# Graph attention with the self features computed turned, as the stationary operand of the logits

**Profile.** The page is one execution under the profiler, slowest core; times in us unless marked ns, Lnnn a source line. Parts: engine busy times, 40 slices in busy tenths (PEclk is TensorE's granted clock), DMA queues, the critical chain, the costliest instruction groups (busy, mean ns, idle before and its releaser), DMA issues.

```text
span 347.2 us, 6542 instructions
## 1 busy us (share of the span) xinstructions
PE 336.4 (97%) x2098; PEld 302.5 (87%) x2098; DVE 292.9 (84%) x535; ACT 132.7 (38%) x295; POOL 77.9 (22%) x115
## 2 busy tenths in 40 slices
PE   4999999999999999999999999999999999999996
PEld 3877767989998999899989998999899989998895
DVE  6876974989798989898989888988898889888782
ACT  5886446422423332333333333333333333333321
POOL 8100002112222222222222222222222222222200
PEclk9999999999999999999999999999999999999999
DMA  7997060042225322442144224422442245130201
GB/s 237 366 328 275 1 245 9 14 135 93 91 68 190 122 93 69 173 134 91 60 169 146 78 73 166 149 68 83 162 146 61 98 150 161 63 123 13 80 32 60
DMA packets 22090, 42.30 MB, mean 122 GB/s; under 512 B 4115, under 2 KB 4115, under 8 KB 22076
## 3 DMA queue, kind: packets, MB, share of 16 engines
q1 hardware_dynamic: 22076, 42.12, 35.9%
HBM read 33.53 MB, written 8.39 MB: 121 GB/s over the span
## 4 chain that ended last, share of the span: by engine, by line
PE 59%; DVE 27%; issue 5%; ACT 5%; DMA 2%; DVEq 1%; ACTq 0%; SPq 0%
PE outP L307 25%; PE lgP L307 23%; DVE cond L720 7%; PE auxP L307 4%; PE trP L493 4%; DVE m_sb L742 4%; DVE mx L749 3%; DVE w L770 3%; DVE m_sb L751 3%; PE trP L307 3%; ACT rs_junk L554 2%; ACT xh L551 2%; DVE m_sb L786 2%; DVE vb L708 1%; DMA xT_sb<-in_wqT 1%
## 5 line engine op out<-in xcount | busy, mean ns | idle before, releaser
L904 POOL TENSOR_TENSOR xl<-xT_sb,xh 128x512 fp32r<-128x512 f32 x32 | 41.3, 1291 | 234.5 <-ACT xh L551 234.5
L626 ACT ACTIVATE m_sb<-trP 128x512 f32<-128x512 f32 x32 | 19.1, 598 | 122.3 <-PE trP L493 122.3
L307 PE MATMUL lgP<-g_hi,xh 128*128 (+1 forms) x256 | 61.0, 320 | 0.4 <-DVE m_sb L742 0.3
L307 PE MATMUL lgP<-g_hi,xl 128*128 (+1 forms) x256 | 58.4, 310 | 0.0
L307 PE MATMUL lgP<-g_lo,xh 128*128 (+1 forms) x256 | 58.2, 309 | 0.0
L307 PE MATMUL outP<-ws_hi,xh 128*128 128x512 f32 x128 | 52.8, 412 | 0.0
L307 PE MATMUL outP<-ws_lo,xh 128*128 128x512 f32 x128 | 50.2, 392 | 0.0
L307 PE MATMUL outP<-ws_hi,xl 128*128 128x512 f32 x128 | 50.2, 392 | 0.0
L307 PEld LDWEIGHTS outP<-vblk,m_sb 128*128 128x128 f32 x384 | 47.7, 192 | 2.4
L617 ACT ACTIVATE m_sb<-m_sb 128x640 f32<-128x640 f32 x32 | 23.6, 739 | 63.0 <-DVE m_sb L751 35.2
L307 PE MATMUL outP<-vblk,m_sb 128*128 (+2 forms) x384 | 45.4, 268 | 0.0
(11 more groups left out here) (168 smaller groups left out, 517.7 us busy)
## 6 DMA issues: line engine op xcount, KB each, us to landing
xT_sb<-in_xT SPq DMA_DIRECT2D x32, 256.0 KB, 2.9
x_sb<-in_x SPq DMA_DIRECT2D x32, 256.0 KB, 2.8
out<-m_sb SPq DMA_DIRECT2D x32, 256.0 KB, 2.0
adj_sb<-in_adj SPq DMA_DIRECT2D x8, 880.0 KB, 4.5
xT_sb<-in_wqT SPq DMA_DIRECT2D x6, 256.0 KB, 4.7
xT_sb<-in_wselfT SPq DMA_DIRECT2D x4, 256.0 KB, 4.4
x_sb<-in_wselfT SPq DMA_DIRECT2D x4, 256.0 KB, 4.8
x_sb<-in_wkT SPq DMA_DIRECT2D x4, 256.0 KB, 3.9
```

The source lines that it names most:

```text
L307: return nc.tensor.matmul(o, a, b, start=start, stop=stop, skip_group_check=True)
L626: nc.scalar.activation(wT[:, 0:4 * P], trP[:, 0, :], ACT.Copy).then_inc(tr_copied, 1)
L904: nc.gpsimd.tensor_tensor(xl[:, s, :, :], xT_sb[:, s, :, :], xh[:, s, :, :].bitcast(F32), ALU.subtract).then_inc(xl_ready, 1)
```

**Starting point.**

| what | value |
|---|---|
| measured, median of 3 runs | 349.28 us (349.06 to 349.63) |
| profiled execution, span | 347.2 us |
| TensorE matmuls busy | 336.4 us, 97%, 2098 instructions |
| VectorE busy | 292.9 us, 84% |
| ScalarE busy | 132.7 us, 38% |
| GpSimd busy | 77.9 us, 22% |
| granted TensorE clock | 9 tenths or more in all 40 slices |
| chain that ended last | TensorE 59%, VectorE 27%, ScalarE 5% |

**Reference program.**

```python
vcq = concat([v, q_exp], -1)           # q_exp: q, or 0 where the row of v sums to 0
self_feat = vcq @ W_self.T + b_self
output = self_feat
for d in range(2):
    A = (adj if d == 0 else swap(adj))[:, :, :20, :]
    cond, vb = A.sum(-1), A @ w_bias + b_bias
    kv = self_feat[:, :20]
    qh = (self_feat @ Wq[d].T + bq[d]).reshape(B, N, 16, 32)
    kh = (kv @ Wk[d].T + bk[d]).reshape(B, 20, 16, 32)
    aff = einsum('bnhd,bmhd->bnhm', qh, kh) / sqrt(32)
    w = softmax(where(cond > 0, aff, -9e15) + vb)          # over the 20
    out_t = einsum('bnhm,bmf->bnhf', w, kv)
    output = output + einsum('bnhf,hgf->bnhg', out_t, Wout[d]) + bout[d]
return v + relu(output)
```

**Modification.** The self features are computed first, in groups of 256 rows, with W_self as the stationary operand, so that they stand turned in PSUM (features on the partitions). ScalarE and VectorE split them into `sh` and `sl`, which are the stationary operand of the logits in the place of `x`; the product of Wq and W_self falls away. The softmax weights stand 64 columns to a head and are turned two heads at a time; the values are added into the PSUM banks of the self features by fp32 matmuls of 42 rows and 32 columns, from partition 0 or 64, and the output is stored turned and turned back on the host. `x` comes in both layouts as before. The sum of the labels moves to GpSimd, the edge rows are turned by matmuls of their own, the key and value weights are used unsplit in fp32, and all loops are unrolled. The core of the diff:

```diff
-            def fold_w(d, c):
...
-                passes(foldP[n % 4], [(wq_hi[d][:, f, cs], wq_lo[d][:, f, cs], w1_hi[:, f, :], w1_lo[:, f, :])
-                                      for f in range(KC)]).then_inc(m_done, 1)
...
-                        o, a = foldP[n % 4], m_sb[:, d * KC + c, ic * P:(ic + 1) * P]
...
+                    o = foldP[n % 4][:, 0:HC * B * DM].rearrange("p (h b n) -> p h b n", h=HC, b=B)
+                    last = mm(o[:, :, :, d * NG:(d + 1) * NG], wq_raw[:, d, c, ic * P:(ic + 1) * P],
+                              keyblk[:, d * KC + c, :, :, :], d == 0, d == 1)
...
+            def consts(b):
+                free(pe, gc_ready, 2 * b)
+                for e in range(2):
+                    o = sP[1][0:VK, e, 0:HALF]
+                    for c in range(KC):
+                        for m in (t_hi, t_lo):
+                            mm(o, cst2[:, c, b, :], m[:, b, c, e * HALF:(e + 1) * HALF], c == 0 and m is t_hi, False)
+                    for r in range(2):
+                        for d in range(ND):
+                            last = mm(o.rearrange("p (h r n) -> p h r n", h=HC, r=2)[:, :, r, d * NG:(d + 1) * NG],
+                                      bq_st[:, d * KC + 2 * r + e, :], keyblk[:, d * KC + 2 * r + e, :, b, :],
+                                      False, r == 1 and d == 1)
+                    last.then_inc(gc_done, 1)
+            def value_rows():
+                pe.wait_ge(gc_ready, 2 * B)
+                for d in range(ND):
+                    pe.wait_ge(wo_in[d], 16)
+                    for c in range(KC):
+                        last = mm(sP[1][0:N20, d, :], s20T[:, c, :], wo_raw[:, d, c, :], c == 0, c == KC - 1)
+                    last.then_inc(v_done, 1)
...
-            def self_rows(i, k):
...
-                for c in range(KC):
-                    for a, g in ((xh, ws_hi), (xh, ws_lo), (xl, ws_hi)):
-                        last = mm(outP[k % 2][:, :], a[:, s, c, :], g[:, c, :],
-                                  c == 0 and a is xh and g is ws_hi, False)
...
-            def values(i, k, b):
...
-                    last = mm(outP[k % 2][:, e * BF:e * BF + n], wT[:, e * P:(e + 1) * P],
-                              vblk[:, b, e * BF:e * BF + n], False, e == NB - 1)
-                last.then_inc(pv_done, 1)
...
+            def self_rows(g, r):
+                pe.wait_ge(xh_ready, g + 1)
+                pe.wait_ge(xl_ready, g + 1)
+                free(pe, fin_ready, 2 * (g - 2) + r + 1)
+                for e in range(2):
+                    c = 2 * r + e
+                    cs = slice(c * P, (c + 1) * P)
+                    o = sP[g % 2][:, r, e * SN:(e + 1) * SN]
+                    for k in range(KC):
+                        mm(o, w1_hi[:, k, cs], xh[:, k, :], e == 0 and k == 0, False)
+                        mm(o, w1_hi[:, k, cs], xl[:, k, :], False, False)
+                        last = mm(o, w1_lo[:, k, cs], xh[:, k, :], False, k == KC - 1)
+                last.then_inc(s_done, 1)
+            def logits(t, first, end):
+                g, k, b = t // 2, t % 2, t // 2 // SPB
+                ns = slice(k * P, (k + 1) * P)
+                if first == 0:
+                    free(pe, masked, t)
+                for c in range(first, end):
+                    pe.wait_ge(sh_ready, 2 * g + c // 2 + 1)
+                    pe.wait_ge(sl_ready, 2 * g + c // 2 + 1)
+                    for a, m in ((sh, t_hi), (sh, t_lo), (sl, t_hi)):
+                        for h in range(2):
+                            mm(lgP[:, h, 0:HALF], a[:, c, ns], m[:, b, c, h * HALF:(h + 1) * HALF],
+                               c == 0 and a is sh and m is t_hi, False)
...
+            def turned(t):
+                pe.wait_ge(wz_ready, t + 1)
+                pe.wait_ge(w_ready, t + 1)
+                free(pe, wT_ready, 2 * t)
+                for e in range(NBLK):
+                    last = nc.tensor.transpose(trP[0:WR, e // 4, e % 4 * P:(e % 4 + 1) * P],
+                                               w_flat[t % 2][:, 2 * e * WB:2 * e * WB + WR], ident[:, :])
+                last.then_inc(tr_done, 1)
+            def values(g):
+                b = g // SPB
+                pe.wait_ge(wT_ready, 4 * (g + 1))
+                pe.wait_ge(vt_in, 16 * VT_DMAS)
+                for e in range(NBLK):
+                    for r in range(2):
+                        rs = slice(r * WB, r * WB + WK)
+                        last = mm(sP[g % 2][e % 4 * DH:(e % 4 + 1) * DH, r, e // 4 * SN:(e // 4 + 1) * SN],
+                                  vt[rs, b, e * DH:(e + 1) * DH], wT[rs, e, :], False, True)
+                last.then_inc(pv_done, 1)
...
+            for g in range(NSG):
+                logits(2 * g, 0, KC)
+                if g == 0:
+                    consts(1)
+                edges(2 * g)
+                if g >= 1:
+                    turned(2 * g - 1)
+                logits(2 * g + 1, 0, 2)
+                if g >= 1:
+                    values(g - 1)
+                else:
+                    value_rows()
+                logits(2 * g + 1, 2, KC)
+                edges(2 * g + 1)
+                if g + 1 < NSG:
+                    if g == 0:
+                        pe.wait_ge(v_ready, ND)
+                    self_rows(g + 1, 0)
+                turned(2 * g)
+                if g + 1 < NSG:
+                    self_rows(g + 1, 1)
+                    turn_edges(g + 1)
+            turned(NT - 1)
+            values(NSG - 1)
...
+            def self_hi(g, r):
+                act.wait_ge(s_done, 2 * g + r + 1)
+                free(act, lg_done, 2 * g)
+                nc.scalar.activation(sh[:, 2 * r:2 * r + 2, :], sP[g % 2][:, r, :].rearrange("p (c n) -> p c n", c=2),
+                                     ACT.Copy).then_inc(sh_ready, 1)
+            def weights_out(t):
+                act.wait_ge(tr_done, t + 1)
+                free(act, pv_done, t // 2)
+                for e in range(2):
+                    nc.scalar.activation(wT[0:WR, 4 * e:4 * e + 4, t % 2 * P:(t % 2 + 1) * P],
+                                         trP[0:WR, e, :].rearrange("p (e n) -> p e n", n=P), ACT.Copy)\
+                        .then_inc(wT_ready, 1)
...
+            def self_lo(g, r):
+                dve.wait_ge(sh_ready, 2 * g + r + 1)
+                nc.vector.tensor_tensor(sl[:, 2 * r:2 * r + 2, :], sP[g % 2][:, r, :].rearrange("p (c n) -> p c n", c=2),
+                                        sh[:, 2 * r:2 * r + 2, :].bitcast(F32), ALU.subtract).then_inc(sl_ready, 1)
...
+            def finish(g):
+                dve.wait_ge(pv_done, g + 1)
+                free(dve, stored[g % 2], 32 * (g // 2))
+                for r in range(2):
+                    nc.vector.scalar_tensor_tensor(outb[:, g % 2, r, :].rearrange("p (c n) -> p c n", c=2),
+                                                   sP[g % 2][:, r, :].rearrange("p (c n) -> p c n", c=2),
+                                                   0.0, xT_sb[g % 3][:, 2 * r:2 * r + 2, :],
+                                                   ALU.max, ALU.add).then_inc(fin_ready, 1)
+            for g in range(NSG):
+                n = g // 2 + 1
+                more = n < NGR
+                shift(2 * g)
+                if more:
+                    edge_bias(n, *((0, 3) if g % 2 == 0 else (6, 9)))
+                if g >= 1:
+                    finish(g - 1)
+                weigh(2 * g)
+                shift(2 * g + 1)
+                if g + 1 < NSG:
+                    self_lo(g + 1, 0)
+                if more and g % 2 == 1:
+                    edge_bias(n, 9, L)
+                    edge_rows(n)
+                if g + 1 < NSG:
+                    row_flags(g + 1)
+                weigh(2 * g + 1)
+                if more and g % 2 == 0:
+                    edge_bias(n, 3, 6)
+                if g + 1 < NSG:
+                    self_lo(g + 1, 1)
+                if more and g % 2 == 1:
+                    edge_cap(n)
+            finish(NSG - 1)
...
+            def conditions(n):
+                pool.wait_ge(adj_in, 16 * (n + 1))
+                nc.gpsimd.tensor_tensor(sum5[:, :, :, :], adj_sb[:, :, 0:5, :], adj_sb[:, :, 5:10, :], ALU.add)\
+                    .then_inc(cond_step, 1)
...
-    return r.results[0]["out"].reshape(B, n, F)
+    return r.results[0]["out"].transpose(0, 3, 2, 1).reshape(B, n, F)
```

More of the change, by code:

```diff
@@ L39 @@
 KC = F // P
+HC = P // DH
+N20 = B * NG
+NV = N20 + B
+SN = 256
 TPG = 4
[L41 to L50, removed]
+WB = 64
+WK = DM + 2
+WR = WB + WK
+NBLK = H // 2
+CR = 96
+CN = 4
+VK = CR + 2 * CN
 NEG = -9000000000000000.0
@@ new lines, in build @@
+        t_lo = sb("t_lo", [P, B, KC, HM], F32R)
+        rep = sb("rep", [P, B, HM], F32R)
+        vt = sb("vt", [P, B, NBLK * DH])
+        area_a = sb("area_a", [P, 2 * KC * F])
+        w1_raw = area_a[:, 0:KC * F].rearrange("p (c n) -> p c n", c=KC)
```

(237 more changed lines are left out.)

830 lines of the change are left out of this document (280 added, 550 removed).

**Outcome.** New time over old: 1.017, so slower.

The changed kernel took 355.74 us (354.51 to 356.03, median of 4 runs), the kernel before beside it 349.45 us; the ratio is 1.017, with a 95% interval of 1.0139 to 1.0201. It is slower by 6.3 us. The profiled executions differ by the same 6.3 us (353.5 us after, 347.2 us before).

The account below looks back on a forecast made before the run. TensorE was taken to bound the loop, busy 99 of 100 us, VectorE close behind. 349 - 19 (start) + 12 (constants, value rows, tail) + 24 (15 longer turns) = 366 us, lowered to 358 us for better overlap; range 336 to 378.

Parts of the forecast that it names:

- The sum behind it: Whole kernel: 349 - 19 (start) + 12 (constants, value rows, tail) + 24 (15 turns at +1.6 us) = 366 us.
- a better overlap: Whole kernel: some of the overlap may be better than summed, so 366 us was lowered to 358 us.
- the values in the loop: Loop: 32 fp32 passes of 256 columns, about 0.22 us each, two overlapping: 3.5 us per 256 rows for 2.8 before.
- the start: Before the loop: weight product and most splits go, first logits at about 45 us for 64.1, 19 us saved.
- the logits would wait for VectorE: Loop: logits wait for VectorE's subtraction and its finish for the values, so TensorE's longer turn is not hidden.
- The named way to the other side: Loop: four or more array tiles at once, values about 1.7 us, turn 17.4 us; faster overall had 0.36.
- the 19.1 us assumed: TensorE's turn of 256 rows in the loop: forecast at 17.5 + 0.3 + 0.7 + 0.7 = 19.2 us, +1.6 us per turn.
- The constants and value rows: Work set against the start's saving: about 9 us of the 19 us saved comes back.
- The tail: End of the kernel: a longer tail returns 3 us of the start's saving.
- The self features at 0.12 us a matmul: Loop, per 256 rows: 48 matmuls of 256 columns for 24 of 512, 5.8 us for 5.5.
- two VectorE subtractions of 0.69 us: Loop: VectorE gains two of about 0.68 us per 256 rows, loses a 3.5 us reduce per 512: a small gain.
- The 340 us that went with the other side: Whole kernel: about 340 us if four or more array tiles run at once; faster overall had 0.36.

**Why the time was right, and the sum behind it was not.**

The prediction was 358 us, in a range from 336 to 378, with slower the likelier; 355.74 us was measured, 6.3 us slower than before. The sum behind it, 366 us before it was moved towards a better overlap, was off in two large terms with opposite signs: the values in the loop cost far less than priced and the start saved far less. That the two nearly cancel, and that the forecast was moved down by about what was left, is luck.

- **Main cause of the outcome.** The start saved 6.8 us where 19 were forecast, and the first turn gave back 11.9. TensorE ran at half clock (0.50) from 25.0 to 45.5 us, through the short key matmuls and the first folds; the 64 key passes took 13.7 us. With 24 wide matmuls added among the short ones the clock stayed at 1.00, the keys took 6.6 us of their own, and the kernel took 351.06 us, 4.7 us less in spite of about 6.6 us of added work. By the stages (7.1 us in the keys, 2.1 in the folds, 0.5 in four transposes) the half clock cost about 10 us, more than the 6.3 us by which the kernel is slower.
- **Second cause, in the loop.** VectorE is held by GpSimd: the edge cap (160 values on each partition that mask the logits of four tiles) took 2.40 us beside a GpSimd subtraction of 2.40 us, and 0.33 us without it. With GpSimd idle in the loop (the low part of `x` and the label sums kept from the first group) the kernel took 349.58 us, and a turn of 256 rows 16.95 us for 17.38. Either cause removed alone leaves the kernel above or level with the one before; both removed gave 346.05 us, a ratio of 0.987 (0.9822 to 0.9919). The Trainium skill, "SBUF — State Buffer", section "Who interferes with whom", says that a VectorE instruction with two SBUF inputs contends with a GpSimd instruction that reads SBUF, and that the later one waits for the whole of the earlier; the trace agrees, the cap ended 0.18 us after the subtraction. The prediction held only that the logits would wait for VectorE, and had no term for GpSimd.
- **The values, the step that failed in the loop.** They were priced at 3.5 us per 256 rows, on the ground that both passes of one fp32 product use the same part of the array, so that only two run at once. The 32 passes took 1.02 us. The price of one pass, 0.22 us, holds up (the value rows took 7.06 / 16 = 0.44 us for twice the columns), so about seven ran at a time; the 16 products stand in eight parts of the array, two halves of its rows by four groups of 32 columns, and the forecast counted the two halves alone. The Trainium skill, "TensorEngine Tiling (Array Packing)", section "Key Properties", states that tiles run in parallel, and the trace agrees with these 1.02 us. The values before had been taken at 2.8 us and were 2.5 us by the starts. With both put right the sum for TensorE's turn is 17.5 + 0.3 + 0.7 - 1.5 = 17.0 us, the 16.95 us measured with GpSimd idle; the GpSimd holds put 0.43 us back. The named way to the other side, four or more parts at once and a turn of 17.4 us, came with the turn of 17.38 us, its number in part by luck, since the values were below the 1.7 us named and the holds were not in it. Against the 19.1 us assumed it is 1.7 us less, 26 us in 15 turns.
- **The start, the step that failed on the other side.** First logits were expected at 45 us, 19 us earlier; they came at 57.3 us, 6.8 us earlier. The sum took every short matmul at full clock. The half clock from 25.0 to 45.5 us is about 10 of the 12 us missing; the rest was not traced to a stage, though the first self matmuls, too, ran at 0.21 us each up to 18 us for 0.12 us behind it.
- **Near in size.** The constants and value rows were to return 9 us, and the first turn returned 11.9 (27.4 us for 15.5), with 7.06 us in the value rows. The tail was to return 3 us and returned 2.7: the last softmax has nothing beside it, and about 2 us of it is half clock again, as the last transposes took 1.92 us for 1.03 and the last values 1.96 us for 1.09 at a granted clock of 0.50. The self features at 0.12 us a matmul and two VectorE subtractions of 0.69 us came as priced.
- **The 340 us that went with the other side did not come,** although its condition did: it held the same start. 366 - 26 + 12 + 3 = 355 us closes the account, with 12 for the start and 3 for the first turn and the tail together.
- **TensorE's turn did not get longer.** The prediction had it at 19.1 us and not hidden. Its work in a turn was 16.95 us for 17.48 before (the turn with GpSimd idle, TensorE on all of the chain). With a third of the self matmuls left out as well, 1.9 us of work, the turn stayed at 16.93 us: by the chain, 6.3 us of logits, transposes and values on TensorE and 10.6 us of finish, softmaxes and `sl` (the low part of the self features) on VectorE make a ring of the same length. With GpSimd at work the same cut made the kernel slower, 387.36 us, since the GpSimd subtraction then fell on the edge biases ahead of `sl`, TensorE waited up to 3.25 us, and behind such waits its clock fell to 0.50, which is 2.7 of the 6.2 us that two turns took longer.

**What to carry to other kernels.**

When a start is rebuilt from many short matmuls, read the clock and the pace of the instructions stretch by stretch: here a stage that was busy almost all the time ran at half clock, and 24 matmuls that nobody reads paid for themselves (351.06 us for 355.74). When work moves to GpSimd to free VectorE, look at which VectorE instructions stand beside it and how long they take there (the cap 2.40 us for 0.33), and whether the next TensorE stage waits for them. Price an engine's relief by the ring of waits that is left, and not by the work that is taken away.

**What was not expected.**

- Taking 1.9 us of TensorE work from each turn made the kernel 31.6 us slower (387.36 us for 355.74), as GpSimd's work fell on other VectorE instructions and TensorE, behind the longer waits, dropped to half clock; without GpSimd the same cut gave 347.55 us, at full clock in the loop.
- Moving the 48 self matmuls of the first group among the keys, with the same work in all, left TensorE at the pace of half clock to about 53 us, and cost 7.2 us (362.97 us), while wide matmuls of 512 columns behind a stretch that had already reached full clock kept it there. What in the order decides it was not tried further.
- In that run the profile's clock column reads 1.00 over a stretch (20.6 to 45.0 us) in which eight key passes took 1.76 us, for 0.98 us with the clock held up; in the changed kernel it reads 1.00 ahead of 18 us, where self matmuls started 0.21 us apart for 0.12 us later. The pace of known instructions is the better witness.
